# A transformer block with routed experts: new order of the attention step, projections in two half contractions, gate rows by way of DRAM

## The chip, the cores and the metric

One NeuronCore of a Trainium2 chip runs the whole kernel. Its engines are TensorE (PE), VectorE (DVE), ScalarE (ACT), GpSimd (POOL) and SyncE (SP); each has its own queue of instructions, and they wait for each other through semaphores. The metric is the device time of one launch in microseconds, here 251.62 us (median of 3 runs, 251.06 to 252.21).

## What is computed

The reference, cut to what matters. There are 8 batches of 512 tokens with 128 features.

```python
mod = (silu(c) @ wmod)                      # per batch: sa, ca, ga, sb, cb, gb, 128 numbers each
ga = sign(ga) * max(|ga|, 0.25); gb likewise
h = layernorm(x) * (1 + ca) + sa
xh = h.reshape(B, T, 8, 16)                 # feature = d * 16 + head
q = einsum('btqh,qdh->btdh', xh, w_q); k, v likewise        # within one head only
q, k = rope(q), rope(k)                     # pairs of features (2i, 2i+1), angle by position
y = softmax(causal(q @ k.T / sqrt(128))) @ v
x = x + ga * y
h = layernorm(x) * (1 + cb) + sb
shared = (silu(h @ gate) * (h @ up)) @ down
expert = argmax(h @ router); score = sigmoid(max(h @ router))
routed = expert's own gate, up and down on h * score        # 32 experts of 128 -> 256 -> 128
out = x + gb * (shared + routed)
```

A head holds the features with one index modulo 16, so a feature of even index depends on features of even index alone, and one of odd index on odd ones alone. RoPE then mixes the pairs (2i, 2i+1).

## The kernel before, in words

The 8 batches go through a software pipeline written out by hand: each engine has a function `step(b)`, called for b = -2 to 7, in which it works on batch b+2 or b+1 (layer norm, projections), b (scores), b-1 (softmax times values), b-2 and b-3 (router, shared expert) and b-4 (scatter of rows to DRAM). A `drain` finishes the last batches. Then VectorE sorts the tokens by expert from counts (`sort`), and the second half of the kernel runs 37 blocks of 128 rows through the experts. That half is not touched.

What sets the order of the work around the change:

- **Start.** SyncE issues the loads one after the other (lines 475 to 491): c, wmod, x of batch 0, the attention weights, the constant table, `sel`, the angles, the router, x of batches 1 to 7, the shared expert; after them a blank fill of `sorted_rows` and the experts' weights. TensorE makes the modulation (lines 690, 693). VectorE makes the gate rows of all batches on 8 partitions (lines 1365 to 1373), then the masked weights (lines 1379 to 1387), then normalises batch 0 (line 1401). TensorE spreads the gate rows over all 128 partitions with selector matmuls (`gate_rows_of`, line 704), and ScalarE copies them out (lines 1085, 1086).
- **Layer norm.** VectorE takes `bn_stats` and `bn_aggr` (`statistics`, lines 1334, 1338), GpSimd the power -0.5 (`rstd_of`, line 592), VectorE normalises (line 1401), TensorE transposes (lines 735, 794), ScalarE applies scale and shift (line 1098). `statistics(b + 2, 0)` is the last thing in VectorE's step, for b = -1 to 5.
- **Projections.** `project(b, n)`, line 743, is one fp32 matmul with 128 rows of contraction and 512 columns, for n = 0 to 3: q, q with its pairs swapped, k, k with its pairs swapped. VectorE multiplies each by the cosines or the sines (`rope_part`, line 1413), GpSimd adds two and two (`rotate`, line 614). In TensorE's step n = 0, 1 and 2 of batch b+1 stand late in step b and n = 3 early in step b+1. V has its own matmuls (`project_values`, line 750), with weights that GpSimd multiplies by the gate row (`value_weights`, line 603).
- **Scores and softmax**: lines 764 and 766 (TensorE), 1421 (VectorE row maximum), 1109 (ScalarE exponential), 773 and 1127 (transposes and their copies), 786 (values), 1427 and 1430 (`attention_out`).
- **Router and shared expert**: `route` line 804, `choose` lines 1438 to 1448, `rank` lines 818 and 820, `ranks_out` lines 1461 to 1477, `score_of` lines 1454 and 1456, `shared_up` line 832, `shared_tanh` line 1172, `shared_act` lines 1487 and 1494, `shared_down` line 852, `shared_out` lines 1510 and 1513. For batches 0 to 4 `shared_out` multiplies the result by the gate on VectorE and adds it; for batches 5 to 7 (`GATED`) the down weights are multiplied by the gate ahead of time on GpSimd.
- **PSUM banks.** Two banks for transposes (`T_USES`), two for projections, V and the shared expert (`Q_USES`), two for scores, one for attention output and one for router and ranks. A use of a bank waits for the use before it to be read out.

## Time and profile before

| | us |
|---|---|
| median of 3 runs | 251.62 |
| profiled execution, its own time | 252.57 |
| its span, first to last instruction | 250.8 |
| TensorE busy | 225.2 (90%) |
| VectorE busy | 180.1 (72%) |
| GpSimd busy | 116.2 (46%) |
| ScalarE busy | 110.6 (44%) |

The busy times are averages over stages that differ, so they are read by stage. The profile gives for each group of instructions its line, the mean duration of one and what ended the idle time ahead of it. An fp32 matmul shows as two records of TensorE. The granted clock is in parts of full speed. The order of the stages: start to 34.8 us, the attention steps to 150.1, their drain and the sort to 179.7, the experts to the end.

### The profile page before, as it was taken

The page shows a single profiled execution, that of the slowest core. Times are in us where ns is not written, and L with a number is a line of the kernel's source. Part 1 is how long each engine was busy: PE and PEld are TensorE (multiplying, and loading weights), DVE is VectorE, ACT ScalarE, POOL GpSimd, SP SyncE. Part 2 cuts the span into 40 slices and gives each one's busy share as a digit, 9 for nine tenths or more (in the row PEclk, how much of TensorE's full clock was granted, in tenths as well). Part 3 has the DMA queues.
Part 4 walks back from the last instruction along what each step waited for, and adds up shares of the span by engine and source line. Part 5 has one row for each costly group of instructions (what it writes and reads, how often), then busy time and mean ns, then how long its engine had stood idle before and what let it go on. Part 6 is the DMA issues. An engine that isn't in the chain of part 4 may idle for free.

```text
span 250.8 us, 5202 instructions
## 1 busy us (share of the span) xinstructions
PE 225.2 (90%) x1561; PEld 179.2 (71%) x1561; DVE 180.1 (72%) x639; ACT 110.6 (44%) x312; POOL 116.2 (46%) x139
## 2 busy tenths in 40 slices
PE   0689999999999999999999999888789999999930
PEld 0434767787977977868968879775389999997510
DVE  2734388989999999999988889886526656655430
ACT  2035453545436247147246272550056766665410
POOL 1322244344133267266353486847106676757460
PEclk9998699999999999999999999999999999999995
DMA  6999999999800002002011394223585676664210
GB/s 145 308 329 359 350 246 354 348 334 295 277 2 3 1 34 96 0 33 97 0 64 66 110 309 170 91 100 128 169 236 148 184 204 172 205 205 124 68 30 13
DMA packets 30973, 40.16 MB, mean 160 GB/s; under 512 B 3929, under 2 KB 26080, under 8 KB 30936
## 3 DMA queue, kind: packets, MB, share of 16 engines
q1 hardware_dynamic: 27704, 31.31, 43.1%
q0 software_dynamic: 3232, 8.41, 9.3%
q8 instruction: 16, 0.26, 0.5%
q14 instruction: 21, 0.17, 0.2%
HBM read 24.80 MB, written 16.22 MB: 164 GB/s over the span
## 4 chain that ended last, share of the span: by engine, by line
PE 58%; DVE 11%; issue 11%; DMA 6%; POOL 4%; SPq 4%; ACT 3%; ACTq 0%; POOLq 0%; DVEq 0%
PE bank L743 12%; PE bank L832 8%; PE bank L786 7%; PE bank L764 6%; PE bank L852 5%; POOL out L677 4%; DMA out<-tok 3%; PE bank L773 3%; PE bank L750 3%; SPq L547 3%; PE bank L804 2%; PE bank L704 2%; DMA w_gu<-in_L_wmod 1%; PE bank L794 1%; DMA tok<-sorted_rows 1%
## 5 line engine op out<-in xcount | busy, mean ns | idle before, releaser
L677 POOL DMA_INDIRECT out<-tok x37 | 36.5, 988 | 31.1 <-DVE tok L1682 19.7
L614 POOL TENSOR_TENSOR arena<-arena 128x512 f32<-128x512 f32 x16 | 20.3, 1267 | 46.7 <-issue 36.9
L628 POOL DMA_INDIRECT sorted_rows<-tok,pos_all x32 | 32.0, 1002 | 11.3 <-issue 8.1
L743 PE MATMUL bank<-arena,late 128*128 128x512 f32 x64 | 35.5, 664 | 1.2 <-ACT arena L1098 0.9
L1017 PE MATMUL bank<-tok,w_gu 128*128 128x128 f32 x256 | 33.9, 276 | 0.9 <-ACT tok L1304 0.9
L832 PE MATMUL bank<-late 128*128 128x256 f32 x128 | 32.7, 380 | 0.0
L1017 PEld LDWEIGHTS bank<-tok,w_gu 128*128 128x128 f32 x256 | 31.1, 192 | 1.3 <-ACT tok L1304 0.8
L1671 DVE TENSOR_TENSOR tok<-tok,bank 128x256 f32<-128x256 f32 x37 | 15.6, 421 | 22.9 <-PE bank L1049 11.6
L1413 DVE TENSOR_TENSOR arena<-bank,tab 128x512 f32<-128x512 f32 x32 | 21.7, 678 | 7.2 <-PE bank L743 7.1
L786 PEld LDWEIGHTS bank<-arena 128*128 128x128 f32 x160 | 21.3, 191 | 7.2 <-issue 6.5
L764 PE MATMUL bank<-arena 128*128 128x128 f32 (+3 forms) x64 | 23.7, 456 | 0.3 <-ACT arena L1109 0.3
L832 PEld LDWEIGHTS bank<-late 128*128 128x128 f32 x128 | 22.0, 191 | 1.7
L1309 ACT ACTIVATE tok<-bank 128x256 f32<-128x256 f32 x37 | 14.2, 384 | 18.0 <-PE bank L1017 13.3
L786 PE MATMUL bank<-arena 128*128 128x128 f32 x160 | 21.8, 275 | 0.0
L1127 ACT COPY arena<-bank 128x128 f32<-128x128 f32 (+3 forms) x32 | 13.7, 431 | 15.4 <-PE bank L773 15.4
L1109 ACT ACTIVATE arena<-bank,neg_max 128x128 f32<-128x128 f32 (+3 forms) x32 | 16.9, 529 | 7.9 <-DVE neg_max L1421 7.8
L1049 PE MATMUL bank<-arena,tok 128*128 128x128 f32 x128 | 19.7, 277 | 0.0
L1421 DVE TENSOR_REDUCE neg_max<-bank 128x1 f32<-128x128 f32 (+3 forms) x32 | 15.4, 483 | 4.0 <-PE bank L766 4.0
L743 PEld LDWEIGHTS bank<-arena,late 128*128 128x128 f32 x64 | 11.3, 206 | 9.3 <-issue 4.0
L1172 ACT ACTIVATE late<-bank 128x256 f32<-128x256 f32 x28 | 10.7, 383 | 15.5 <-PE bank L832 15.4
L1049 PEld LDWEIGHTS bank<-arena,tok 128*128 128x128 f32 x128 | 16.9, 192 | 0.8 <-issue 0.8
L592 POOL TENSOR_TENSOR rstd<-var_eps,minus_half 128x4 f32<-128x4 f32 x16 | 16.6, 1040 | 1.3
(166 smaller groups left out, 438.6 us busy)
## 6 DMA issues: line engine op xcount, KB each, us to landing
sorted_rows<-w_gu SPq DMA_DIRECT2D x1, 6352.5 KB, 24.9
tok<-sorted_rows SPq DMA_DIRECT2D x32, 192.5 KB, 3.2
w_gu<-in_L_ffn_routed_gate_w SPq DMA_DIRECT2D x4, 1024.0 KB, 13.2
w_gu<-in_L_ffn_routed_up_w SPq DMA_DIRECT2D x4, 1024.0 KB, 11.8
tok<-in_L_attn_x SPq DMA_DIRECT2D x8, 256.0 KB, 5.3
sorted_rows<-sorted_rows SPq DMA_DIRECT2D x20, 48.1 KB
tok<-sorted_rows SPq DMA_DIRECT2D x20, 48.1 KB
out<-tok POOLq DMA_INDIRECT x37
```

Of the source, the lines that this page charges most:

```text
L592: nc.gpsimd.tensor_tensor(rstd[:, n], var_eps[:, n], minus_half[:, :], ALU.pow).then_inc(rstd_done, 1)
L614: nc.gpsimd.tensor_tensor(qkt[:, b.k % 2, m], rope_parts[:, 2 * m], rope_parts[:, 2 * m + 1], ALU.add).then_inc(rot_done, 1)
L628: nc.gpsimd.indirect_dma_start(out=sorted_rows, out_offset=bass.IndirectOffsetOnAxis(ap=pos_all[:, b.k, j:j + 1], axis=0), in_=tok[:, b.k, ...
L677: nc.gpsimd.indirect_dma_start(out=out_rows, out_offset=bass.IndirectOffsetOnAxis(ap=rows_in[:, o.k % RING, C_NUM:C_NUM + 1].bitcast(I32), ...
L743: nc.tensor.matmul(to[:, :], w_qk[:, n], ht[:, b.k % 2], start=True, stop=True).then_inc(full, 1)
L764: nc.tensor.matmul(BS[j % 2][:, 0:(j + 1) * P], qkt[:, b.k % 2, 0, j * P:(j + 1) * P], qkt[:, b.k % 2, 1, 0:(j + 1) * P], start=True, stop ...
L786: last = nc.tensor.matmul(BY[:, j * D:(j + 1) * D], probs_t[:, j % 2, k], values_of[:, b.k % 2, k], start=(k == 0), stop=(k == j))
L832: last = nc.tensor.matmul(to[:, gu * T // 2:(gu + 1) * T // 2], w_sgu[:, gu, ch * P:(ch + 1) * P], ht2[:, b.k % 2, half * T // 2:(half + 1 ...
L1017: last = nc.tensor.matmul(to[:, n * P:(n + 1) * P], w_gu[:, b.k, n * P:(n + 1) * P], rows_t[:, b.k % 2], start=True, stop=True)
L1049: last = nc.tensor.matmul(RD[b.k % 2][:, 0:D], r_act_t[:, b.k % 3, ch], w_down[:, b.k, ch], start=(ch == 0), stop=(ch == FC - 1))
L1109: nc.scalar.activation(probs[:, j % 2, 0:(j + 1) * P], BS[j % 2][:, 0:(j + 1) * P], ACT.Exp, bias=neg_max[:, j:j + 1], scale=1.0, accum_ou ...
L1413: V.tensor_tensor(rope_parts[:, n], BQ[bk][:, :], sines if n % 2 else cosines, ALU.mult).then_inc(q_out[bk], 1)
```

## The change

- The two projections of q are one product of the even features and one of the odd features, each a contraction over 64 rows, and so for k. The normalised rows are written with even features first, so `ht` has the even ones on partitions 0 to 63 and the odd ones on 64 to 127. `project(b, n)` issues four matmuls of 64 rows and 256 columns, which alternate between the two row halves and between two banks. VectorE still makes four products of 512 columns.
- All four projections of a batch stand together in step b-1; the order within the step is new on all engines, and all seven banks share one table of uses.
- First statistics: batches 0 and 1 at the start, 2 and 3 in step 0, 4 in step 1, 5 and 6 in step 2, 7 in step 3. None in steps 4 to 7.
- At the start VectorE normalises batch 0 before it makes the weights and the gates. Gate rows go to DRAM (`gates`, 8 rows of 1 KB) from ScalarE's queue, then come back to all partitions: one load for the V gates (512 KB), and four on SyncE's queue for the gates of the output (512 KB each). The selector matmuls and their copies are gone. SyncE's blank fill and the experts' weights are issued behind the four loads.
- ScalarE's exponential of c waits for c alone; half of each attention weight is loaded from ScalarE's queue.
- The down weights are multiplied by the gate on GpSimd for every batch, and `shared_out` is one addition. The sigmoid is tanh and identity on ScalarE instead of two small VectorE operations. `choose` and `ranks_out` work in PSUM, with one copy more (`counts`).

```diff
+def step_uses(b):
+    return [
+        ("p2", b - 1, 1), ("p3", b - 1, 2), ("s0", b - 2, 3), ("down", b - 3, 1), ("n1", b + 1, 2), ("pv", b, 1),
+        ("p0", b, 0), ("q0", b + 1, 2), ("q1", b + 1, 3), ("k0", b + 1, 0), ("k1", b + 1, 1), ("s1", b - 2, 2),
+        ("h2", b - 2, 3), ("p1", b, 0), ("n2", b - 1, 1), ("s2", b - 2, 2), ("s3", b - 2, 0)]
...
+        def load_weight_rows(engine, m):
+            for n, w in enumerate((w_q, w_k, w_v)):
+                engine.dma_start(w_rep[m * HALF:(m + 1) * HALF, n],
+                                 w.rearrange("q d h -> q (d h)").unsqueeze(1).broadcast_to([HEAD_D, HEADS // 2, D])
+                                 ).then_inc(s_weights, 16)
...
+            load_x(0)
+            load_x(1)
+            rows_2i = table.rearrange("(i two) n -> two i n", two=2)
+            sp.dma_start(tab[:, 0:C_HEAD], table[:, 0:C_HEAD]).then_inc(s_table, 16)
+            sp.dma_start(tab[:, C_HEAD:C_COS], rows_2i[:, :, C_HEAD:C_COS]).then_inc(s_table, 16)
+            load_weight_rows(sp, 0)
+            sp.dma_start(tab[0:HALF, C_COS:C_REV], rows_2i[0, :, C_COS:C_REV]).then_inc(s_angles, 16)
+            sp.dma_start(tab[HALF:P, C_COS:C_SIN], rows_2i[1, :, C_SIN:C_REV]).then_inc(s_angles, 16)
+            sp.dma_start(tab[HALF:P, C_SIN:C_REV], rows_2i[1, :, C_COS:C_SIN]).then_inc(s_angles, 16)
+            sp.dma_start(tab[:, C_REV:], table[:, C_REV:]).then_inc(s_angles, 16)
             sp.dma_start(w_router[:, :], gate_w).then_inc(s_router, 16)
-            for b in range(1, NB):
-                sp.dma_start(tok[:, b, :, C_BASE:C_BASE + D], x_tok[:, b]).then_inc(s_x[1], 16)
+            for b in range(2, NB):
...
+            sp.wait_ge(gates_kept, 16)
+            for j in range(TILES):
+                sp.dma_start(tok[:, :, j, C_GATE:C_GATE + D], gates[:, D:2 * D].unsqueeze(0).broadcast_to([P, NB, D])
+                             ).then_inc(rows_out_done, 16)
...
+            def gate_down(b, dest):
+                if b.k == 0:
+                    pool.wait_ge(s_shared_w, 48)
+                    pool.wait_ge(rows_out_done, 16 * TILES)
+                elif b.k < GATED:
+                    bk, before = place_of("down", b + -1)
+                    pool.wait_ge(b_full[bk], before + 1)
+                nc.gpsimd.tensor_tensor(dest.rearrange("p (c n) -> p c n", c=FC), w_sd[:, :, :],
+                                        tok[:, b.k, 0:1, C_GATE:C_GATE + D].broadcast_to([P, FC, D]), ALU.mult
+                                        ).then_inc(sd_gated, 1)
...
+                if b.k == -2:
+                    casts()
+                if b.k == -1:
+                    rotate(At(0), 0)
+                    rotate(At(0), 1)
+                    value_weights(At(0))
+                    return
                 if in_range(b + -4, NB):
                     scatter(b + -4, 0)
-                if in_range(b + 2, NB):
-                    rstd_of(b + 2, 0)
+                if in_range(b + -2, GATED):
+                    gate_down(b + -2, w_sd_now[:, :])
+                if in_range(b + 1, NB):
+                    value_weights(b + 1)
...
+                if b.k == 0 and n == 0:
+                    pe.wait_ge(w_made, 4)
                 if n == 0:
                     read_out("n1", b)
-                to, full = product_bank(f"p{n}", b)
-                nc.tensor.matmul(to[:, :], w_qk[:, n], ht[:, b.k % 2], start=True, stop=True).then_inc(full, 1)
+                banks = [bank_for(PROJECTED[2 * n + m], b) for m in range(2)]
+                for part in range(2):
+                    cols = slice(part * T // 2, (part + 1) * T // 2)
+                    for m, (to, full) in enumerate(banks):
+                        rows = slice(m * HALF, (m + 1) * HALF)
+                        last = nc.tensor.matmul(to[:, cols], w_qk[rows, n], ht[rows, b.k % 2, cols], start=True, stop=True)
+                        if part:
+                            last.then_inc(full, 1)
...
                     probs_turned(b + -1, 3)
                 if in_range(b, NB):
-                    project(b, 3)
+                    scores(b, 0)
                 if in_range(b + -1, NB):
                     values(b + -1, 2)
                     values(b + -1, 3)
                 if in_range(b, NB):
-                    project_values(b)
+                    scores(b, 1)
+                if in_range(b + -2, NB):
+                    shared_up(b + -2, 0)
                 if in_range(b + -3, NB):
                     shared_down(b + -3)
+                if in_range(b + -2, NB):
+                    rank(b + -2)
                 if in_range(b + 1, NB):
                     normed_t(b + 1)
-                if in_range(b + -2, NB):
-                    shared_up(b + -2, 0)
                 if in_range(b, NB):
-                    scores(b, 0)
-                if in_range(b + -2, NB):
-                    rank(b + -2)
-                if in_range(b, NB):
-                    scores(b, 1)
+                    scores(b, 2)
+                    project_values(b)
+                    probs_turned(b, 0)
                 if in_range(b + 1, NB):
                     project(b + 1, 0)
                     project(b + 1, 1)
-                if in_range(b, NB):
-                    scores(b, 2)
-                    probs_turned(b, 0)
                 if in_range(b + -2, NB):
-                    rows_again(b + -2)
                     shared_up(b + -2, 1)
                 if in_range(b, NB):
                     scores(b, 3)
-                    probs_turned(b, 1)
-                if in_range(b + 1, NB):
-                    project(b + 1, 2)
+                if in_range(b + -2, NB):
+                    rows_again(b + -2)
                 if in_range(b, NB):
                     values(b, 0)
-                if in_range(b + -2, NB):
-                    shared_up(b + -2, 2)
+                    probs_turned(b, 1)
                 if in_range(b + -1, NB):
                     second_t(b + -1)
                 if in_range(b + -2, NB):
+                    shared_up(b + -2, 2)
                     shared_up(b + -2, 3)
...
+            load_weight_rows(act, 1)
+            act.wait_ge(s_c, 16)
             nc.scalar.activation(c_exp[:, :], c_cols[:, :], ACT.Exp, scale=-1.0).then_inc(c_exp_done, 1)
-            def gates_out(n):
-                act.wait_ge(rows_full, n + 1)
-                both = BS[n % 2][:, :].rearrange("p (b g d) -> p b g d", b=2, g=2)
-                nc.scalar.copy(gate_rows[:, 2 * n:2 * n + 2], both[:, :, 0]).then_inc(value_gates, 1)
-                nc.scalar.copy(tok[:, 2 * n:2 * n + 2, :, C_GATE:C_GATE + D],
-                               both[:, :, 1:2].broadcast_to([P, 2, TILES, D])).then_inc(rows_out_done, 1)
+            def gates_out():
+                act.wait_ge(g_step, G_STEPS)
+                act.dma_start(gates, g_rows[:, :]).then_inc(gates_kept, 16)
+                act.wait_ge(gates_kept, 16)
+                act.dma_start(gate_rows[:, :, :], gates[:, 0:D].unsqueeze(0).broadcast_to([P, NB, D])
+                              ).then_inc(value_gates, 16)
...
+            def score_of(b):
                 act.wait_ge(top_done, b.count(1, 1))
-                nc.scalar.activation(top_exp[:, b.k % 2], top_logit[:, b.k % 2], ACT.Exp, scale=-1.0).then_inc(sig_exp, 1)
+                if b.k == 0:
+                    act.wait_ge(consts_made, CONSTS)
+                nc.scalar.activation(top_exp[:, b.k % 2], top_logit[:, b.k % 2], ACT.Tanh, scale=0.5).then_inc(sig_tanh, 1)
+                act.wait_ge(sig_tanh, b.count(1, 1))
+                nc.scalar.activation(score[:, b.k % 2], top_exp[:, b.k % 2], ACT.Identity, bias=half_col[:, :], scale=0.5
+                                     ).then_inc(score_done, 1)
...
-            statistics(At(0), 0, early=True)
+            statistics(At(0), 0)
+            statistics(At(1), 0)
...
+            def weights_made():
+                dve.wait_ge(s_weights, 16 * 6)
+                dve.wait_ge(s_table, 32)
+                head = tab[:, C_HEAD:C_HEAD + D]
+                for n, scale in ((0, GAMMA), (1, 1.0)):
+                    for m in range(2):
+                        rows = slice(m * HALF, (m + 1) * HALF)
+                        V.scalar_tensor_tensor(out=w_qk[rows, n].rearrange("p (twice i) -> p twice i", twice=2),
+                                               in0=halves(w_rep[rows, n])[:, m:m + 1].broadcast_to([HALF, 2, HALF]), scalar=scale,
+                                               in1=halves(head[rows])[:, m:m + 1].broadcast_to([HALF, 2, HALF]),
+                                               op0=ALU.mult, op1=ALU.mult).then_inc(w_made, 1)
...
-                    dest = normed2[:, j] if n else normed[:, b.k % 2, j]
-                    last = V.tensor_scalar(dest, tok[:, b.k, j, C_BASE:C_BASE + D], mean_var[:, n, j, 0:1], rstd[:, n, j:j + 1],
+                    dest = normed2[:, j] if n else normed[:, b.k % 2, j].rearrange("p (two i) -> p i two", two=2)
+                    of = tok[:, b.k, j, C_BASE:C_BASE + D]
+                    last = V.tensor_scalar(dest, of if n else of.rearrange("p (i two) -> p i two", two=2),
+                                           mean_var_of(b, n)[:, j, 0:1], rstd[:, n, j:j + 1],
...
-            def shared_out(b):
-                bk, before = product_of("down", b)
-                dve.wait_ge(q_full[bk], before + 1)
-                shared = BQ[bk][:, :].rearrange("p (j d) -> p j d", j=TILES)
-                V.tensor_tensor(shared, shared, tok[:, b.k, :, C_GATE:C_GATE + D], ALU.mult).then_inc(gated, 1)
-                dve.wait_ge(gated, b.count(1, 1))
-                base = tok[:, b.k, :, C_BASE:C_BASE + D]
-                V.tensor_tensor(base, base, shared, ALU.add).then_inc(q_out[bk], 1)
+                shared = BANK[bk][:, first * D:end * D].rearrange("p (j d) -> p j d", d=D)
+                V.tensor_tensor(base, base, shared, ALU.add).then_inc(b_out[bk], 1)
             def step(b):
-                if in_range(b, NB):
-                    rope_part(b, 0)
                 if in_range(b + -2, NB):
                     normalise(b + -2, 1)
                 if in_range(b + -1, NB):
                     row_max(b + -1, 2)
                 if in_range(b, NB):
-                    rope_part(b, 1)
+                    for n in range(len(PROJECTED)):
+                        rope_part(b, n)
                 if in_range(b + -3, NB):
-                    score_of(b + -3)
                     shared_act(b + -3, 1)
                 if in_range(b + -1, NB):
                     row_max(b + -1, 3)
-                if in_range(b, NB):
-                    rope_part(b, 2)
                 if in_range(b + -3, NB):
                     ranks_out(b + -3)
+                    shared_act(b + -3, 2)
+                    shared_act(b + -3, 3)
                 if in_range(b + 1, NB):
                     normalise(b + 1, 0)
-                if in_range(b + -3, NB):
-                    shared_act(b + -3, 2)
-                    shared_act(b + -3, 3)
+                if b.k == 2:
+                    statistics(At(5), 0)
+                if in_range(b, NB):
+                    row_max(b, 0)
+                if b.k == 0:
+                    statistics(At(2), 0)
                 if in_range(b + -2, NB):
                     choose(b + -2)
-                if in_range(b, NB):
-                    rope_part(b, 3)
+                if b.k in (1, 2, 3):
+                    statistics(At({1: 4, 2: 6, 3: 7}[b.k]), 0)
                 if in_range(b + -1, NB):
                     attention_out(b + -1)
                     statistics(b + -1, 1)
                 if in_range(b + -3, NB):
-                    shared_out(b + -3)
-                if in_range(b, NB):
-                    row_max(b, 0)
+                    gated_out(b + -3, "down", 0, TILES)
                 if in_range(b + -2, NB):
                     shared_act(b + -2, 0)
                 if in_range(b, NB):
                     row_max(b, 1)
-                if in_range(b + 2, NB):
-                    statistics(b + 2, 0)
+                if b.k == 0:
+                    statistics(At(3), 0)
```

## Rows read from the trace of the kernel before

**Rows 1.** The page: busy time, share and instructions of each engine.

```profile
PE 225.2 (90%) x1561; PEld 179.2 (71%) x1561; DVE 180.1 (72%) x639; ACT 110.6 (44%) x312; POOL 116.2 (46%) x139
```

**Rows 2.** Windows: length, then busy us of PE, PEld, DVE, ACT, POOL; clock; DMA.

```profile
24.00:28.00 4.00, 4.00 (x13) 2.76 (x13) 0.69 (x1) 1.29 (x2) 0.85 (x1) 0.50 1.06 360
46.50:62.90 16.40, 16.27 (x102) 12.60 (x101) 14.89 (x56) 9.00 (x25) 6.64 (x9) 1.00 1.07 322
62.90:80.85 17.95, 17.95 (x118) 14.41 (x117) 17.14 (x62) 8.50 (x25) 5.49 (x7) 1.00 0.29 95
80.85:98.90 18.05, 18.05 (x119) 14.58 (x119) 17.21 (x60) 8.73 (x26) 9.61 (x11) 1.00 0.10 35
134.80:150.10 15.30, 15.03 (x108) 12.79 (x107) 13.38 (x42) 7.60 (x25) 8.07 (x10) 1.00 0.59 172
```

**Rows 3.** Timeline of VectorE in one step: start, us, line, operation.

```profile
98.97 1.12 DVE L1401 TENSOR_SCALAR arena<-tok,mean_var,rstd 128x128 f32<-128x128 f32 x4
...
106.33 0.70 DVE L1510 TENSOR_TENSOR bank<-bank,tok 128x512 f32<-128x512 f32 x1
...
109.24 0.86 DVE L1334 BATCH_NORM_STATS2 stats<-tok 128x6 f32<-128x128 f32 x4
...
110.43 0.66 DVE L1413 TENSOR_TENSOR arena<-bank,tab 128x512 f32<-128x512 f32 x1
...
113.09 0.16 DVE L1454 TENSOR_SCALAR top_den<-top_exp 128x4 f32<-128x4 f32 x1
...
113.38 0.39 DVE L1487 SCALAR_TENSOR_TENSOR late<-late,bank 128x256 f32<-128x256 f32 x1
...
116.83 1.12 DVE L1401 TENSOR_SCALAR arena<-tok,mean_var,rstd 128x128 f32<-128x128 f32 x4
```

**Rows 4.** The chain of waits, step from 62.9: start, us, line, records.

```profile
72.56 1.77 PE bank L743 x4
...
77.59 0.86 PE bank L743 x2
...
82.90 0.90 PE bank L743 x2
```

**Rows 5.** Timeline of TensorE, first overflow block: matmuls of 32 output columns.

```profile
228.69 0.27 PE L985 MATMUL bank<-tab,tok 128*128 128x128 f32 x1
228.89 0.40 PE L1025 MATMUL bank<-w_gu,tok 128*32 x1
228.89 0.42 PE L1025 MATMUL bank<-arena,tok 128*32 128x256 f32 x3
...
229.89 0.71 PE L1049 MATMUL bank<-arena,tok 128*128 128x128 f32 x4
```

**Rows 6.** Timeline of the start, all engines; brackets: idle time before, releaser.

```profile
8.82 0.40 DVE L1365 TENSOR_SCALAR g_sign<-bank 8x256 f32<-8x256 f32 x1
...
10.35 0.41 DVE L1373 SCALAR_TENSOR_TENSOR g_rows<-g_sign,g_abs 8x256 f32<-8x256 f32 x1
...
11.68 1.11 DVE L1401 TENSOR_SCALAR arena<-tok,mean_var,rstd 128x128 f32<-128x128 f32 x4
...
14.96 5.25 PE L743 MATMUL bank<-arena,late 128*128 128x512 f32 x6 [0.93 <-ACT arena L1098]
...
19.61 1.26 POOL L614 TENSOR_TENSOR arena<-arena 128x512 f32<-128x512 f32 x1 [0.84 <-DVE arena L1413]
...
26.07 1.92 PE L750 MATMUL bank<-late,arena 128*128 128x128 f32 x8
...
34.76 0.83 PE L786 MATMUL bank<-arena 128*128 128x128 f32 x6
```

**Rows 7.** DMA issues: count, KB each, median us from issue to landing.

```profile
w_gu<-in_L_ffn_routed_gate_w SPq DMA_DIRECT2D x4, 1024.0 KB, 13.2
tok<-in_L_attn_x SPq DMA_DIRECT2D x8, 256.0 KB, 5.3
...
late<-in_L_ffn_shared_down_w SPq DMA_DIRECT2D x1, 128.0 KB, 4.2
```

480 lines of the change are left out of this document (214 added, 266 removed).

## The prediction

> **What bounds the kernel now.** I read the page first: TensorE is busy for 225.2 us of the 250.8 us span and VectorE for 180.1 us [rows 1]. An average hides the stages, so the windows come next. In the step from 80.85 to 98.90 us TensorE is busy for all of its 18.05 us, in the one before for all of 17.95 us, and VectorE for about 17.2 us in each [rows 2]. The rest of VectorE's time is small: its timeline of one full step, from one normalisation of rows to the same one a step later, takes 116.83 - 98.97 = 17.86 us [rows 3]. So both engines are full there, and a step gets shorter only if both get work taken off. The chain of waits runs over TensorE's lines in such a step, the projections of line 743 among them [rows 4]. The last step (134.80 to 150.10) is TensorE's too, 15.03 of 15.30 us [rows 2]. The start, up to 34.8 us, is a chain of handoffs [rows 6]. GpSimd's 116.2 us and ScalarE's 110.6 us leave both with room [rows 1].
>
> **Projections on TensorE.** The step from 62.9 us has three entries of line 743 in its chain: 1.77, 0.86 and 0.90 us, 3.53 us together for eight records of 512 columns, 0.43 us each when nothing is waited for (0.86 / 2) [rows 4]. The change issues eight matmuls of 256 columns, so 16 records of half that, 0.215 us. One after the other they are 16 x 0.215 = 3.44 us: nothing gained. If the two row halves run side by side they are 1.72 us, and as a matmul's second record has to follow its own first one, the two halves run one record apart, 0.22 us more: 1.94 us. No row shows two row halves of the array at once. The nearest row is the other way of dividing it: line 1025, 128 rows into 32 output columns, starts four matmuls at the same 228.89 us, and the next full one (line 1049) starts at 229.89 us [rows 5]. That is 16 records of 256 columns in 1.00 us against 16 x 0.215 = 3.44 us, so dividing the array does work. Ideal would be 0.86 us, so entering and leaving costs about 0.14 us; I take 0.2. The bounds are 3.44 + 0.2 = 3.64 us (no overlap) and 1.72 us (full overlap, free switches). I take 1.94 + 0.2 = 2.14 us, since the nearest row shows overlap nearly in full. The gain is 3.53 - 2.14 = 1.4 us a step.
>
> The Trainium skill (TensorEngine Tiling (Array Packing), Key Properties) says that changing the tiling mode drains TensorE; the trace agrees as far as 0.14 us around line 1025 goes. Its page TensorE: Matmul & The Clock Gate (Part 3) gives 3.07 times for four row tiles, 77% of the ideal. By that figure a step's projections would be an estimated 1.72 / 0.77 + 0.2 = 2.4 us, and the time below 2 us longer; no run here shows row tiles yet.
>
> **VectorE in a step.** From the full 17.86 us go: the first statistics of one batch (line 1334 at 109.24 to the next work at 110.43 us: 1.19 us), the gate multiplication of line 1510 (0.70 us), and the two operations of the score (113.09 to 113.38: 0.29 us) [rows 3]. A copy of 32 counts comes on top; the nearest row is the 0.16 us of line 1454, and no more than 0.3 us. Steps 4 to 7 are then 17.86 - 2.18 + 0.2 = 15.9 us, below TensorE's 18.05 - 1.4 = 16.65 us. Step 3 keeps one batch of statistics: 17.1 us, and VectorE sets its end. Step 2 takes two batches, but has nothing of batch b-3 yet: TensorE had 16.27 us of work in it and VectorE 14.89 us [rows 2], so 14.89 + 1.19 = 16.1 us at most; a part of that spills over from neighbouring steps. I take 15.0 to 16.1, and 1.2 us as gained. The strided reads of the normalisation (four of 0.28 us in 1.12 us [rows 3]) cost between nothing and the double; I take nothing, because the operation handles as many elements, and 1.1 us a step is the other end. VectorE's 0.75 us of slack covers most of that in steps 4 to 7; in step 3 it would show.
>
> **What is moved.** The gate multiplication of the down weights goes to GpSimd, 0.7 us or less a step, beside at most 9.6 us of work in 18 us [rows 2]; covered. The scores' tanh and identity add 0.2 to 0.4 us to ScalarE's 8.7 us of 18 [rows 2]; covered, but ScalarE's `scaled_out` waits for them, and behind it stand the exponentials, if ScalarE gets behind. All four products of rotation now come together at the head of a step, behind row_max(b-1, 2), and two GpSimd additions of 1.26 us [rows 6] follow before `scores(b, 0)`. TensorE has values, transposes and route to do in between, about 2 us and the tail of the step before. VectorE was never late there, and stays 0.75 us ahead a step; that is thin.
>
> **Steps, summed.** Step 1: 1.4. Step 2: 1.2. Step 3: 17.95 - 17.1 = 0.85. Steps 4, 5, 6: 1.4 each, 4.2. Step 7 has no projection left and had one of four: 0.9 [rows 4]. Together 8.55 us. In the drain the score leaves VectorE's queue three times, of which I count 0.3 us in all.
>
> **The start.** Now the gates come first: 8.82 to 10.76 us on VectorE, the normalisation comes at 11.68, the first projection at 14.96; the six records there take 5.25 us, 0.875 each and not 0.43, so TensorE is at its lower level (1.2 GHz) [rows 6]; it had stood idle before. At 24 to 28 us the granted clock is 0.50 again [rows 2]. V's first matmuls come at 26.07, and step 1 starts at 34.76 us [rows 6]. After the change: the modulation is out at about 8.5 us (exp no longer waits for wmod, two small matmuls more), normalisation to 9.7, weights to 10.8, gates to 12.7 (the same 1.94 us). Projections of batch 0 begin at about 12 and end at about 15.5 at the lower clock; four multiplications and two additions of 1.26 us, and scores(0, 0) starts at 18.5. Then the new wait: `project_values(0)` stands behind scores(0, 2) and needs the gate rows, and everything of TensorE is queued behind it. The write to DRAM is priced by the shared down weights, 4.2 us to landing, the read by the loads of x, 5.3 us [rows 7], as they ran beside the same backlog; with two issues of 0.4 us the rows are there at 12.7 + 0.4 + 4.2 + 0.4 + 5.3 = 23.0, the V weights at 23.5. Bounds: half of each (18.5 us, then rotation is last), and twice 13.2 us, the landing time of the 1 MB loads in a full queue [rows 7], 39 us. Behind it in step 0 come V 0.9, the projections 1.9, scores(0, 3) 1.0, and transposes and values 0.7: 4.5 us at full clock, 9 at the lower one. I take 6.3, as part will be at either level. Step 1 starts at 29.8 instead of 34.8: 5.0 us.
>
> The sum against the profiled execution's 252.57 us: 252.57 - 8.55 - 0.3 - 5.0 = 238.7. The median of the runs stands 0.95 us below that execution, so 237.7 us. The experts' half is unchanged, and the later loads have over 100 us of room: DMA has fallen to a share of 0.10 to 0.29 from 63 to 99 us [rows 2].
>
> **Rivals.**
> - *Row halves run one after the other.* For it: no row shows them together. Against: rows 5. TensorE's step is 18.05 + 0.1; the start still gives 5 less 1.7 for slow projections. Step 7 keeps its 0.9, as its projection moved ahead, but that is paid in step 0. 251.6 - 3.5 = 248 us. Chance 0.12.
> - *VectorE and the handoffs set the step, not TensorE.* Row maximum, four products and GpSimd's sums are now one chain, and strided reads may cost up to 1.1 us. Steps 3 to 6 would stay at about 17.2: 3.2 us instead of 5.05, steps 1 and 2 give 1 less. 241 us with the start as forecast. Chance 0.12.
> - *The start gives its full gain*: the gate rows at 19 and the clock up at once: 4 us more, 234 us. Chance 0.08.
> - *Slower: the gate rows come late.* This is the one step with a new wait ahead of all of TensorE's work. It decides when they land later than about 35 us: V's matmuls were at 26.07, plus 8.85 us gained elsewhere. At twice 13.2 us they land at 39, V starts at 39.5: 251.6 + 13.4 - 8.85 = 256 us. For it: the DMA share stands at 1.06 at 24 us [rows 2] and in a full queue 1 MB took 13.2 us. Against: the blank fill and the experts' loads, which filled it, are now issued behind the gate loads. Chance 0.08, of which 0.02 falls within 0.5%. The Trainium skill (DMA: Bandwidth & Descriptors, Issuing engines are not separate DMA queues) says that DMAs of all issuing engines share the same 16 DMA engines and interleave, so ScalarE's queue is no way around a backlog; how long that is, the trace after will show.
>
> **How the numbers follow.** Forecast 0.60, the four rivals 0.40. The range leaves out the serial case (0.12) and the late gates (0.08), and takes in 241 and 234 with the bounds of the unknown costs on them (full overlap, 0.2 us a step and more; strided reads; 2.4 us of the skill's figure): 231 to 246. About 0.5% (1.3 us) is what a measurement of this kernel can tell from no change. Faster: 0.60 + 0.12 + 0.08 + 0.10 of the serial case = 0.90. Same: 0.02 + 0.02 = 0.04. Slower: 0.06.
>
> **What would show it.** Right: steps 4 to 6 of 16.4 to 16.9 us with TensorE full and VectorE at 15 to 16; a batch's 16 projection records over 1.9 to 2.2 us, with starts of the two halves in pairs; V's first matmuls at 21 to 25 us, waiting for GpSimd and behind it the DMA; step 1 at 28 to 31.5 us. Wrong: 3.4 us of projections a step; TensorE idle ahead of the first scores of a step, with GpSimd's sum as the releaser; steps 4 to 6 over 17; V's first matmuls after 30 us.

## The result, and the profile after

The changed kernel takes 247.96 us (median of 4 runs, 247.73 to 248.99) where the kernel before takes 251.92 us beside it (4 runs, 251.06 to 252.61). The ratio is 0.9881, with a 95% interval of 0.9833 to 0.9929: 4 us faster, not 14. It lies outside the predicted range. Ratios and intervals here are taken over fast runs alone, those within 1.5% of the fastest of their kernel. Its profiled execution took 247.88 us, the span is 246.1 us. The page after, against [rows 1]:

```profile
PE 210.4 (86%) x1613; PEld 177.2 (72%) x1613; DVE 182.2 (74%) x625; ACT 106.2 (43%) x312; POOL 119.2 (48%) x144
```

TensorE lost 14.8 us of busy time, but the span only 4.7. VectorE has fewer operations (625 for 639) and is busy for longer: some of its operations are drawn out. Up to 180 us its long ones take 7.8 us more than the median of their group, and 1.7 us before (counting those over by 0.2 us).

To see where, I take the steps from the first routing matmul (line 852, before 804) of one to that of the next. The windows of the steps 2 to 7 of the changed kernel (length; then busy time of PE, PEld, DVE, ACT, POOL; clock; DMA):

```profile
46.91:63.64 16.73, 14.92 (x110) 12.62 (x108) 15.19 (x61) 8.41 (x26) 6.04 (x8) 1.00 1.09 340
63.64:80.53 16.89, 16.77 (x125) 14.30 (x124) 16.09 (x60) 8.52 (x26) 6.12 (x8) 1.00 1.01 307
80.53:97.10 16.57, 16.57 (x126) 14.30 (x125) 15.47 (x48) 8.53 (x26) 9.35 (x12) 1.00 0.11 40
97.10:114.04 16.94, 16.72 (x126) 14.38 (x124) 16.29 (x50) 8.52 (x26) 9.89 (x12) 1.00 0.12 45
114.04:132.05 18.01, 16.79 (x125) 14.38 (x124) 17.28 (x56) 8.52 (x26) 10.28 (x12) 1.00 0.13 48
132.05:146.75 14.70, 14.37 (x105) 12.36 (x104) 12.84 (x42) 7.70 (x25) 7.27 (x9) 1.00 0.38 106
```

TensorE fills step 4 and nearly fills 3 and 5. In step 2 it idles for 1.8 us, in step 6 for 1.2. The clock stands at 1.00 in all of them, so a lower clock is no part of these lengths. With the same cut in the trace before (in us, gained and forecast too):

| stretch | before | after | gained | forecast |
|---|---|---|---|---|
| start, to step 1's first values | 34.76 | 33.23 | 1.5 | 5.0 |
| step 1, from there to the routing | 12.67 | 13.68 | -1.0 | 1.4 |
| step 2 | 16.10 | 16.73 | -0.6 | 1.2 |
| step 3 | 17.92 | 16.89 | 1.0 | 0.85 |
| steps 4, 5, 6 | 17.85, 18.26, 17.85 | 16.57, 16.94, 18.01 | 2.4 | 4.2 |
| step 7 | 15.28 | 14.70 | 0.6 | 0.9 |
| the rest, to the end of the span | 100.11 | 99.35 | 0.8 | 0.3 |
| sum | 250.8 | 246.1 | 4.7 | 13.85 |

Step 5 of the kernel before is a long one in this profile: 18.26 us, where the kernel before without one multiplication (below) has 17.85. So 0.4 us of the gain in steps 4 to 6 is not there against that run, which may be chance or the missing multiplication. Some expectations below use another cut, from the values matmuls of one step to those of the next; by it step 1 is 12.2 us and step 2 17.45 us.

**The start.** From its timeline after, against [rows 6]: start, us, engine, line, operation; in brackets the idle time before and what ended it.

```profile
12.08 3.78 PE L787 MATMUL bank<-arena,late 64*128 64x256 f32 x16 [1.03 <-DVE w_v_full L1414]
...
18.70 0.77 PE L807 MATMUL bank<-arena 128*128 128x128 f32 x2 [2.85 <-POOL arena L645]
...
25.43 2.08 PE L796 MATMUL bank<-late,arena 128*128 128x128 f32 x8 [2.55 <-POOL late L634]
...
27.65 3.51 PE L787 MATMUL bank<-arena,late 64*128 64x256 f32 x16
...
33.23 0.71 PE L832 MATMUL bank<-arena 128*128 128x128 f32 x4 [0.46 <-ACT arena L1169]
```

The first scores come at 18.70 us (forecast 18.5). Then TensorE stands still for 2.55 us until GpSimd has made the V weights, and GpSimd waited for the gate rows:

```profile
24.92 0.45 POOL L634 TENSOR_TENSOR late<-w_v_full,late 128x128 f32<-128x128 f32 x1 [6.37 <-DMA late<-gates]
```

The list of DMA issues has that read at 6.2 us:

```profile
late<-gates ACTq DMA_DIRECT2D x1, 512.0 KB, 6.2
```

Behind it, the 16 records of the projections take 3.51 us, and in later steps 2.00. In these later steps the records of the two row halves start in pairs, 7 ns apart, and the next pair 0.21 us behind.

**Step 1.** Three engines in its timeline:

```profile
39.29 2.00 PE L787 MATMUL bank<-arena,late 64*128 64x256 f32 x16
...
39.76 1.04 POOL L623 TENSOR_TENSOR rstd<-var_eps,minus_half 128x4 f32<-128x4 f32 x1
...
40.84 1.12 DVE L1448 TENSOR_SCALAR late<-tok,mean_var,rstd 128x128 f32<-128x128 f32 x4 [1.16 <-POOL rstd L623]
...
42.34 2.47 DVE L1461 TENSOR_TENSOR arena<-bank,tab 128x512 f32<-128x512 f32 x4
...
44.36 0.41 PE L816 MATMUL bank<-tab,arena 128*128 128x128 f32 x2 [1.69 <-DVE arena L1461]
```

VectorE waits for GpSimd's root, its rotations stand behind that, and TensorE waits 1.69 us for the third of them: the transposes p1 use the bank of k0 in the new table. **Step 2** has a wait of its own, beside one of 0.80 us for a rotation at L880:

```profile
50.39 0.86 DVE L1372 BATCH_NORM_STATS2 stats<-tok 128x6 f32<-128x128 f32 x4
...
54.55 0.42 DVE L1535 SCALAR_TENSOR_TENSOR late<-late,bank 128x256 f32<-128x256 f32 x1
...
55.12 2.00 PE L787 MATMUL bank<-arena,late 64*128 64x256 f32 x16 [1.01 <-DVE late L1535]
```

**Before step 6** one small VectorE operation has become long:

```profile
112.12 0.29 DVE L1509 TENSOR_REDUCE rank_own<-own_rank 128x4 f32<-128x128 f32 x1
...
112.44 1.99 DVE L1512 TENSOR_SCALAR past_first<-rank_own 128x4 f32<-128x4 f32 x1
...
113.12 1.27 POOL L645 TENSOR_TENSOR arena<-arena 128x512 f32<-128x512 f32 x1
...
115.76 0.63 PE L816 MATMUL bank<-tab,arena 128*128 128x128 f32 x4 [0.74 <-DVE late L1535]
```

L1512 works on four elements a partition; in steps 2 and 3 it takes 0.17 us. Here it ends with GpSimd's sum, and the shared expert's read-out L1535 behind it is late for TensorE. One step earlier it took 1.47 us, one and two steps later 0.30 and 0.60. In the trace before, the same operation never passed 0.21 us:

```profile
98.49 0.17 DVE L1471 TENSOR_SCALAR past_first<-rank_own 128x4 f32<-128x4 f32 x1
```

One other operation with its inputs in SBUF was held there, beside three products of GpSimd; its median is 0.29 us:

```profile
148.54 1.88 POOL L657 TENSOR_TENSOR arena<-late,tok 128x256 f32<-128x256 f32 x3
148.75 1.18 DVE L1465 TENSOR_TENSOR own_rank<-ranks,onehot 128x128 f32<-128x128 f32 x1
```

In the chain of waits after, L1512 stands on the path:

```profile
112.44 2.00 DVE past_first L1512
116.31 1.16 DVE arena L1448 x4
```

### The profile page after: what moved, and what is told of

Its sections match the earlier page's. It is cut to its first block, busy times and chain, and to the rows that moved or that the text cites. A ratio compares the mean times of both kernels' runs of the same rounds, so it can differ in the third digit from the quotient of the medians.

```text
span 246.1 us, 5334 instructions
## 1 busy us (share of the span) xinstructions
PE 210.4 (86%) x1613; PEld 177.2 (72%) x1613; DVE 182.2 (74%) x625; ACT 106.2 (43%) x312; POOL 119.2 (48%) x144
## 4 chain that ended last, share of the span: by engine, by line
PE 63%; DVE 17%; issue 8%; POOL 3%; DMA 2%; SPq 2%; ACT 1%; ACTq 0%; POOLq 0%; DVEq 0%
PE bank L1057 11%; PE bank L880 9%; PE bank L832 6%; PE bank L1089 6%; PE bank L787 5%; PE bank L807 5%; PE bank L903 5%; PE bank L816 3%; DVE arena L1461 2%; PE bank L796 2%; PE bank L1065 2%; PE bank L852 2%; DMA w_gu<-in_L_attn_w_v 2%; DVE tok L1478 2%; DVE stats L1372 2%
## 5 line engine op out<-in xcount | busy, mean ns | idle before, releaser
L880 PE MATMUL bank<-late 128*128 128x256 f32 x128 | 32.6, 387 | 1.3 <-DVE arena L1461 1.3
L621 POOL TENSOR_SCALAR var_eps<-mean_var 128x4 f32<-128x4 f32 x16 | 3.6, 227 | 58.3 <-DVE mean_var L1376 58.3
L807 PE MATMUL bank<-arena 128*128 128x128 f32 (+3 forms) x64 | 24.4, 467 | 3.2 <-POOL arena L645 2.8
L880 PEld LDWEIGHTS bank<-late 128*128 128x128 f32 x128 | 21.9, 190 | 6.5 <-DVE arena L1461 3.1
L1461 DVE TENSOR_TENSOR arena<-bank,tab 128x512 f32<-128x512 f32 x32 | 20.0, 681 | 7.6 <-PE bank L787 7.3
L832 PE MATMUL bank<-arena 128*128 128x128 f32 x160 | 22.7, 279 | 0.5 <-ACT arena L1169 0.5
L832 PEld LDWEIGHTS bank<-arena 128*128 128x128 f32 x160 | 20.3, 191 | 2.0 <-ACT arena L1169 0.9
L787 PE MATMUL bank<-arena,late 64*128 64x256 f32 x128 | 19.3, 449 | 2.0 <-DVE w_v_full L1414 1.0
L1169 ACT COPY arena<-bank 128x128 f32<-128x128 f32 (+3 forms) x32 | 13.7, 430 | 11.5 <-PE bank L816 11.5
L787 PEld LDWEIGHTS bank<-arena,late 64*128 64x128 f32 x128 | 14.1, 221 | 5.5 <-issue 2.4
```

The lines of the kernel that those rows point to most:

```text
L787: last = nc.tensor.matmul(to[:, cols], w_qk[rows, n], ht[rows, b.k % 2, cols], start=True, stop=True)
L807: nc.tensor.matmul(BS[j % 2][:, 0:(j + 1) * P], qkt[:, b.k % 2, 0, j * P:(j + 1) * P], qkt[:, b.k % 2, 1, 0:(j + 1) * P], start=True, stop ...
L832: last = nc.tensor.matmul(BY[:, j * D:(j + 1) * D], probs_t[:, j % 2, k], values_of[:, b.k % 2, k], start=(k == 0), stop=(k == j))
L880: last = nc.tensor.matmul(to[:, gu * T // 2:(gu + 1) * T // 2], w_sgu[:, gu, ch * P:(ch + 1) * P], ht2[:, b.k % 2, half * T // 2:(half + 1 ...
L1461: V.tensor_tensor(rope_parts[:, n], BANK[bk][:, :], sines if n % 2 else cosines, ALU.mult).then_inc(b_out[bk], 1)
```

## The experiments

The edits are to the changed kernel unless said otherwise. Ratios are to the kernel before, run beside each on the same chip; its median was 251.9 to 252.4 us.

**Row halves after one another.**

```diff
-  last = nc.tensor.matmul(to[:, cols], w_qk[rows, n], ht[rows, b.k % 2, cols], start=True, stop=True)
+  last = nc.tensor.matmul(to[:, cols], w_qk[0:HALF, n], ht[0:HALF, b.k % 2, cols], start=True, stop=True)
```

> The changed kernel with both half contractions on the same 64 rows (partitions 0 to 63 for both; the odd features are left out of q and k, so scores and routing change, and only the steps up to 145 us are compared). Theory (the row halves run side by side): a batch's 16 records take 3.5 us in place of 2.0, steps 3 to 5 grow from 16.6-16.9 us to 18.0-18.4, and the whole gets 6 to 9 us slower. Rival (the halves hardly overlap, the gain in the steps came from VectorE's shorter queue): 16 records stay within 0.3 us and the steps too.

Measured: the 16 records take 3.72 us,

```profile
76.52 3.72 PE L787 MATMUL bank<-arena,late 64*128 64x256 f32 x16
```

and steps 3 to 6 take 18.59, 18.29, 18.28 and 18.29 us, not 16.89, 16.57, 16.94, 18.01. (The whole, 305 us, says nothing, as the routing changed.) The overlap of the two row halves is real and worth 1.7 us where TensorE sets the step (1.3 in step 5 and 0.3 in step 6, where VectorE holds the changed kernel up). The change's main idea holds.

**One batch of statistics a step** (4 in step 2, 5, 6 and 7 in steps 3, 4 and 5).

```diff
-  if b.k == 2:
-      statistics(At(5), 0)
...
-  if b.k in (1, 2, 3):
-      statistics(At({1: 4, 2: 6, 3: 7}[b.k]), 0)
+  if b.k in (2, 3, 4, 5):
+      statistics(At(b.k + 2), 0)
```

> The changed kernel with first statistics of one batch in each of steps 2 to 5 (batches 4 to 7), none in step 1, in place of one, two and one in steps 1 to 3. Theory (VectorE's queue set step 2): step 2 falls from 17.45 us by about 1.2, step 1 by 0.3 at most, steps 4 and 5 grow by 0 to 0.6 each, as VectorE had 0.8 to 1.1 us free there; the whole 0.5 to 1.5 us faster. Rival (step 2 is set by waits for handoffs, not by the amount of VectorE's work): step 2 stays within 0.3 us, the whole the same or up to 1 us slower.

Measured: ratio 0.9901 (0.9859 to 0.9943). Step 2 stayed at 16.73 us and the wait of 1.01 us at L787 with it; steps 3 to 6 were 17.01, 16.90, 18.39 and 18.08. One batch still stood at the same place in step 2, and what went had filled idle time. Step 5 got 1.45 us longer: L1518, held for 1.89 us just ahead of it, makes TensorE wait 0.73 us, and V's matmuls wait another 0.73 us for L1544, which stands behind the added statistics.

```profile
96.70 1.89 DVE L1518 TENSOR_TENSOR pos_all<-past_first,rank_own 128x4 int32<-128x4 f32 x1
```

The whole is no better than the changed kernel. Step 2 was left open.

**The V gate of batch 0 left out.**

```diff
-  pool.wait_ge(value_gates, 16)
   if b.k == 0:
       pool.wait_ge(w_made, 5)
+      nc.gpsimd.tensor_copy(w_value[:, 0], w_v_full[:, :]).then_inc(wv_ready, 1)
+      return
+  pool.wait_ge(value_gates, 16)
```

> The changed kernel with the V weights of batch 0 copied without the gate (its gate is left out), so nothing in step 0 waits for the gate rows. Theory (the gate rows' way by DRAM cost the start): V's first matmuls start at about 22.9 us in place of 25.4, step 1 starts 1.5 to 2.5 us earlier, the whole 1.5 to 2.5 us faster. Rival (the next wait takes its place: VectorE's products, GpSimd's sums and TensorE's lower clock): step 1 starts less than 1 us earlier.

Measured: ratio 0.9718 (0.9639 to 0.9797). V starts at 23.04 us, the projections behind it take 2.00 us and not 3.51, and step 1 starts at 28.99 us, 4.2 us earlier. So the wait costs twice: 2.4 us itself, and 1.8 us through TensorE's speed behind it. That is more than the 1.5 to 2.5 us expected. But step 2 took 18.21 us: the granted clock was 0.50 from 43 to 47 us, and 1.5 us went back.

**TensorE kept busy at the start.**

```diff
+  pe.wait_ge(g_step, 2)
+  for _ in range(3):
+      nc.tensor.matmul(BY[:, 0:3 * P], ident, tab[:, 0:3 * P], start=True, stop=True)
```

and three more ahead of `project_values(0)`.

> The changed kernel with six matmuls of 384 columns more on TensorE, unread, in the two waits of step 0 (three ahead of the first scores, three ahead of V's first matmuls). Theory (the projections of batch 1, 3.5 us in place of 2.0, and V's matmuls, 2.1 in place of 1.1, paid for TensorE's lower clock): with TensorE busy through the waits they take 2.0 to 2.6 and 1.1 to 1.5 us, and step 1 starts 1 to 2.5 us earlier. Rival (the added matmuls only delay what stands behind them, the clock stays low): 3.5 us stays, step 1 the same or up to 1.5 us later.

Measured: 249.2 us (246.69 to 251.56). V starts at 25.43 as before. Its matmuls take 1.16 us and not 2.08, but the projections still 3.40, and step 1 starts at 32.34, 0.9 us earlier. V's matmuls also took 1.16 us in the run with the statistics at the start, which has no added matmuls, so even this gain isn't shown to be theirs. Later the clock falls all the same (0.64 from 43 to 47 us). The theory fell for the projections, and the whole gained nothing.

**Places made on GpSimd** (L1512, L1515, L1518 moved).

```diff
+  pool.wait_ge(rank_step, b.count(RANK_STEPS, 5))
+  g.tensor_scalar(past_first[:, :], rank_own[:, :], float(P), float(CAP - P), ALU.is_ge, ALU.mult)
...
-  V.tensor_scalar(past_first[:, :], rank_own[:, :], float(P), float(CAP - P), ALU.is_ge, ALU.mult
```

> The last three operations of a batch's places (L1512, L1515, L1518, on tiles of 128x4 elements) run on GpSimd, five small operations a batch there, and first has two buffers; all else as in the changed kernel. In its trace such an operation takes 170 to 240 ns on VectorE, but where GpSimd holds a weight product (L645) beside it 1465 and 1989 ns. Theory, VectorE is held by GpSimd's operations and steps 5 and 6 pay for it: with the three gone, step 5 falls from 16.9 to at most 16.3 us and step 6 from 18.0 to 16.5 us, and the whole by 1.5 to 3 us, to some 245.5. Rival, step 6 is long by VectorE's sheer work (the three cost 0.65 us where nothing holds them): step 6 falls by 0.6 us and the whole by 0.5 to 1 us. Second rival, the hold passes to whatever VectorE does beside GpSimd (another operation is held instead), or GpSimd's five operations delay its rotations: no change or slower.

Measured: ratio 1.002 (0.9982 to 1.0059). The second rival came true: the hold passed to the next operation beside GpSimd's sum, the normalisation (1.28 and 1.17 us for one of its four, where 0.39 is usual). In step 6:

```profile
114.74 1.28 POOL L647 TENSOR_TENSOR arena<-arena 128x512 f32<-128x512 f32 x1
...
115.00 1.94 DVE L1468 TENSOR_SCALAR arena<-tok,mean_var,rstd 128x128 f32<-128x128 f32 x4
```

Step 6 fell by 0.8, step 5 rose by 0.4, and the last scatter moved from 170.95 to 174.80 us, as much as the span grew (246.1 to 249.9). That GpSimd's additional work put it off is the nearest reading; no run took it apart.

**Statistics of batches 4 to 7 at the start.**

```diff
+  if b.k == 1:
+      for k in range(4, NB):
+          statistics(At(k), 0)
   if in_range(b, NB):
       for n in range(len(PROJECTED)):
           rope_part(b, n)
```

Their old places in steps 1 to 3 are empty.

> The first statistics of batches 4 to 7, which the changed kernel takes one by one in its later steps, all stand ahead of the rotations of batch 1, where VectorE is idle for 6.3 us (23.5 to 29.8 us) in the changed kernel; they are 4 x 1.5 us. Theory, step 2 is long (17.45 us where 16.4 were there before the change) because VectorE is full from 48.7 to 62.8 us: step 2 falls by 1.0 us or a little more, steps 3 and 4 by up to 0.3 us, step 1 starts within 0.4 us of 33.2; the whole 1 to 1.5 us less. Rival, step 2 is long because of the hand-overs between TensorE and VectorE at the matmuls that share a bank, not VectorE's sum: step 2 stays within 0.3 us. If the statistics do not fit in the idle time, step 1 starts later by as much as they exceed it.

Measured: 247.31 us, ratio 0.9789 (0.9738 to 0.9841). Step 3 fell by 0.32 us as expected. Step 2 took 18.41 us, but with the clock at 0.50 from 47 to 52 us, so it decides nothing on the statistics at full clock.

**Rotations ahead of the normalisation in steps 1 and 2.**

```diff
+  late = b.k in (2, 3)
-  if in_range(b + -2, NB):
+  if in_range(b + -2, NB) and not late:
       normalise(b + -2, 1)
...
           rope_part(b, n)
+  if late:
+      normalise(b + -2, 1)
```

> In steps 1 and 2 VectorE takes the row maximum and the four rotations ahead of the normalisation of the second layer norm, which in the changed kernel stands ahead of them and waits for GpSimd's reciprocal root (1.16 us in step 1, 0.38 us in step 2). Theory, this wait holds the rotations behind it and through the shared bank the keys' projection (p1 waited 1.69 us for VectorE's L1461): that wait of TensorE falls to 0.3 us or less and step 1 from 12.2 to 11.2 us, step 2 by 0.3 us. Rival, the time is then lost at the next matmuls that want the normalised rows (h2 and the shared expert's): step 1 stays within 0.3 us.

Measured: ratio 0.9917 (0.9885 to 0.995); step 1 took 14.5 us to its routing and not 13.7, and step 2 19.44 us, with the clock at 0.50 from 48 to 54 us. The wait at L816 is gone, but a longer one stands at L840: what the rival named, though it cost 0.8 us where the rival allowed 0.3. Its cause is the same hold: beside GpSimd's sums the four normalisations take 2.74 us and not 1.12.

```profile
42.26 2.48 POOL L645 TENSOR_TENSOR arena<-arena 128x512 f32<-128x512 f32 x2
42.60 2.74 DVE L1448 TENSOR_SCALAR late<-tok,mean_var,rstd 128x128 f32<-128x128 f32 x4
...
45.39 0.66 PE L840 MATMUL bank<-tab,late 128*128 128x128 f32 x4 [2.76 <-DVE late L1448]
```

**Gates first, token reads behind them.**

```diff
-  sp.wait_ge(gates_kept, 16)
+  sp.wait_ge(value_gates, 16)
...
-  weights_made()
   gates_made()
+  weights_made()
```

(The first is SyncE's; the other two are VectorE's, which makes the gates and weights, not ScalarE.)

> ScalarE makes the gates ahead of the other weights' work in its list, and SyncE starts the reads of the token rows after the gate rows have landed, not after they were written, so that nothing of its queue stands beside the gate rows' read. Theory, the start is bound by when the gate rows are in every partition (24.9 us by GpSimd's product, of which 18.6 to 24.5 us is the read with the token loads beside it): values of batch 0 start 1.5 to 3 us earlier (22.5 to 24 us, not 25.4), the projections of batch 1 too, and step 1 starts 1 to 2.5 us before 33.2 us; the whole 1 to 2 us less. Rival, the read takes as long alone, or the weights that were put behind the gates become the late ones: values of batch 0 start within 0.5 us of 25.4 and the whole stays or grows.

Measured: 245.39 us, ratio 0.973 (0.9658 to 0.9801). The V weights are made at 22.23 us, V starts at 23.00 without a wait, step 1 at 28.63 us. What was forecast for the start is to be had, though by another order. Both parts of the edit show in the trace: the read of the gate rows is issued at 16.95 us and not 18.61, and takes 5.2 us and not 6.2, as SyncE's four reads no longer run beside it. But:

```profile
39.92 0.41 PE L816 MATMUL bank<-tab,arena 128*128 128x128 f32 x2 [1.69 <-DVE arena L1461]
40.52 0.72 PE L840 MATMUL bank<-tab,late 128*128 128x128 f32 x4 [0.19 <-DVE arena L1461]
41.03 1.07 PE L832 MATMUL bank<-arena 128*128 128x128 f32 x4
```

Behind the idle 1.69 us the four values matmuls take 1.07 us, and 0.61 in the changed kernel's profile; step 2 takes 18.21 us.

**The changed kernel again**, unedited.

> The changed kernel as it is, as the reference for the others on the same chip. Every theory: within 1% of 248.0 us, ratio to the kernel before 0.983 to 0.993. If the granted clock of TensorE falls in step 1 or 2 (43 to 53 us) in this profile and not in the first one, the steps there are up to 2.5 us longer, and the later steps stay at 16.6 to 17.0 us.

Measured: six runs, 244.46 to 249.63 us, median 248.36, beside 252.09 of the kernel before; the ratio, 0.9794 (0.9719 to 0.9869), rests on two of the six. The one at 244.46 had a mean clock of 0.986, four of the others 0.957 to 0.960. The profiled one, 248.25 us, had 0.66 from 43 to 47 us; its steps 1 and 2 take 14.45 and 16.84 us, 0.9 us more than in the first profile. So the fall costs something, but the mean clock doesn't order the times: in the four runs of the result 0.986 went with 247.88 us and 0.964 with 247.73. What made 244.46 us isn't shown, as that run has no profile.

**Gates first, statistics spread.**

```diff
+  if b.k == 1:
+      statistics(At(4), 0)
   if in_range(b, NB):
       for n in range(len(PROJECTED)):
           rope_part(b, n)
...
-  if b.k == 2:
+  if b.k == 1:
       statistics(At(5), 0)
```

and 6 and 7 in steps 2 and 3.

> Gates made ahead of the other weights and token reads behind the landed gate rows, as in the run before (0.973), and the first statistics spread: batch 4's ahead of the rotations of batch 1, batch 5's in step 1, 6's in step 2, 7's in step 3, so that step 2 has one batch less. Theory, VectorE's sum sets step 2: route to route it falls by 0.5 to 1.2 us against the kernel with the gates alone at the same clock, the whole is 243.5 to 245 us. Rival, batch 4's 1.5 us ahead of the rotations delay step 1 by as much as they save later: 245 to 246.5 us, no gain over the gates alone.

Measured: 244.45 us, ratio 0.9694 (0.9638 to 0.9749), within the spread of the gates alone. The whole is what the theory gave, but its mechanism did not show: step 2 stayed at 18.21 us at the same low clock, and step 1 started 1.3 us later, as the rival said. At the low clock step 2 took 18.21 us with two batches of statistics in it, 18.21 with one, and 18.41 with none: there it isn't VectorE's statistics that set it.

**The kernel before, without a VectorE multiplication.**

```diff
-  V.tensor_tensor(shared, shared, tok[:, b.k, :, C_GATE:C_GATE + D], ALU.mult).then_inc(gated, 1)
-  dve.wait_ge(gated, b.count(1, 1))
```

> The kernel before, with the gate multiplication of the shared expert's output (VectorE, 0.70 us a batch) left out; the output lacks the gate. Theory, TensorE alone sets the steps there (it was busy for all of 17.95 and 18.05 us): the steps stay within 0.2 us and the whole within 0.5% of 252. Rival, VectorE sets them as much (17.86 us of work a step): steps 3 to 6 fall by 0.5 to 0.7 us each and the whole by 2 to 3 us.

Measured: ratio 0.9999 (0.9966 to 1.0032). VectorE's work in a step of the kernel before fell from 17.01 to 16.34 us, and the step stayed at 17.85 us. VectorE's last 0.7 us did not set those steps; TensorE was busy for all of them. The output lacks the gate.

**Plain order in the first normalisation.**

```diff
-  dest = normed2[:, j] if n else normed[:, b.k % 2, j].rearrange("p (two i) -> p i two", two=2)
+  dest = normed2[:, j] if n else normed[:, b.k % 2, j]
```

> The changed kernel with the first normalisation in plain order, not strided: q and k are then computed from columns in another order than their weights have (the output is off, and the routing of rows changes with it, so only the steps are compared and not the whole). Theory, the strided form costs little: the operation takes 342 to 350 ns and not 393, which is 0.2 us a step of VectorE's time, and steps 3 to 5 stay within 0.2 us of 16.6 to 16.9. Rival, it is what uses up VectorE's lead: steps 1, 2 and 6 fall by 0.5 us or more.

Measured, in a single run: 341 ns for 393 (medians), and steps 3 to 6 of 16.89, 16.57, 16.98 and 18.03 us, as they were. The strided form costs nothing that shows. Steps 1 and 2 (13.99 and 18.42 us) had the low clock and tell nothing.

**Ranks in PSUM.**

```diff
-  rank_own = sb("rank_own", [P, TILES])
+  rank_own = BR[:, R0 + (TILES + 1) * E:R0 + (TILES + 1) * E + TILES]
+  past_ps = BR[:, R0 + (TILES + 1) * E + TILES:R0 + (TILES + 1) * E + 2 * TILES]
...
-  pe.wait_ge(rank_step, b.count(RANK_STEPS, 4 - RANK_STEPS))
+  pe.wait_ge(pos_done, b.k)
...
-  V.tensor_scalar(past_first[:, :], rank_own[:, :], float(P), float(CAP - P), ALU.is_ge, ALU.mult
+  V.tensor_scalar(past_ps, rank_own, float(P), float(CAP - P), ALU.is_ge, ALU.mult
```

> The changed kernel, with a batch's own ranks and the first intermediate of its places kept in the PSUM bank of the routing, so that L1512, L1515 and L1518 each read an operand from PSUM and none reads from SBUF alone; TensorE's routing matmuls wait for the whole of the batch before. Theory, what held these operations (1465 and 1989 ns where 237 are usual, ends just behind GpSimd's sum L645) is that both operands lie in SBUF, where GpSimd works too: they take under 300 ns in every step, step 6 falls from 18.0 us by 0.8 us or more and step 5 by 0.2 us or more, the whole by 1 to 2 us. Rival, any VectorE operation at that moment is held, whatever it reads: an operation of 1.2 us or more remains and step 6 stays at 17.9 us or more.

Measured: ratio 0.9828 (0.9779 to 0.9876). The same place ahead of step 6:

```profile
111.19 0.17 DVE L1513 TENSOR_SCALAR bank<-bank 128x4 f32<-128x4 f32 x1
111.20 1.28 POOL L646 TENSOR_TENSOR arena<-arena 128x512 f32<-128x512 f32 x1
111.39 0.16 DVE L1516 SCALAR_TENSOR_TENSOR past_first<-bank,first 128x4 f32<-128x4 f32 x1
...
111.59 0.16 DVE L1519 TENSOR_TENSOR pos_all<-past_first,bank 128x4 int32<-128x4 f32 x1
```

All three run beside GpSimd's sum at their usual length, and so in all eight batches (the first of them 0.17 us each time). Step 5 is 16.56 us and step 6 17.18, 0.4 and 0.8 less. The theory holds: it is the operands in SBUF. The whole doesn't show it by itself, as its interval overlaps those of the changed kernel.

**Step 1's idle time filled.** Gates first, and:

```diff
   values(b, 0)
+  if b.k == 1:
+      for _ in range(2):
+          nc.tensor.matmul(BY[:, P:4 * P], ident, tab[:, 0:3 * P], start=True, stop=True)
   probs_turned(b, 1)
```

> The kernel with the gates first (0.973 in its call), and two more matmuls of 384 columns in step 1 ahead of the turned probabilities, in the 1.69 us in which TensorE waits for VectorE's rotation; their result is never read. Theory, TensorE's clock falls to its lower level behind that idle time (0.50 from 43 to 47 us in p_gates_first, four values matmuls 1.07 us and not 0.61), and this costs the following step 1.3 to 1.5 us (18.2 us where 16.73 us stood at full clock): the granted clock stays at 1.00 through 41 to 52 us, the step is 16.7 to 16.9 us, the whole 1 us less than the gates alone, 244 us or below. Rival, the fall comes from somewhere else (the idle times of the start, for example): the clock falls all the same and nothing is gained.

Measured: 243.25 us, ratio 0.9669 (0.9631 to 0.9707).

```profile
37.98 1.46 PE L968 MATMUL bank<-tab 128*128 128x384 f32 x4
39.83 0.41 PE L816 MATMUL bank<-tab,arena 128*128 128x128 f32 x2 [0.39 <-DVE arena L1464]
...
40.90 0.61 PE L832 MATMUL bank<-arena 128*128 128x128 f32 x4
```

TensorE idles for 0.39 us and not 1.69, the values take 0.61 us, the granted clock is 1.00 through 52 us, and step 2 takes 16.73 us. The six runs have a mean clock of 0.978 to 0.988, where the four with the gates alone had 0.962 to 0.986. Work that nobody reads took 1.5 us off step 2 in this profile. In the whole it is less certain: the interval overlaps that of the gates alone (0.9658 to 0.9801), and is clear of the next run's, which has the gates first, the idle time and the low clock.

**Normalisation between the rotations in step 1**, with the gates first.

```diff
-  if in_range(b + -2, NB):
+  if in_range(b + -2, NB) and b.k != 2:
       normalise(b + -2, 1)
...
+  if b.k == 2 and n == 2:
+      normalise(b + -2, 1)
   rope_part(b, n)
```

> The kernel with the gates first, and in step 1 alone VectorE does two of the four rotations ahead of the normalisation of batch 0's second layer norm and two behind it, so that neither the rotations wait for GpSimd's root nor the normalised rows for all four. Theory, the order sets step 1's length: TensorE's wait of 1.69 us at L816 falls below 1 us and step 1 (12.4 us in p_gates_first, 28.63 to 41.03) by 0.5 us or more. Rival, VectorE's four normalisations are then held beside GpSimd's sum, as they were where all of them stood behind the rotations (2.74 us for four): the wait moves to L840 and step 1 is as long as before or longer.

Measured: ratio 0.9767 (0.973 to 0.9803). TensorE's wait at L816 grew to 1.94 us; step 1 took 12.7 us to its end and not 12.4. The theory that a better order within VectorE shortens step 1 fell for both orders tried.

**The three that gained, together** (gates first, step 1 filled, ranks in PSUM).

> The three edits that gained, together: gates made ahead of the other weights and token reads behind the landed gate rows, two matmuls that fill TensorE's idle time in step 1, and a batch's own ranks in PSUM. Alone against the kernel before on their chips: 0.967 for the first two, 0.983 for the third where the changed kernel has 0.979 to 0.988. Theory, they lie at different places and add: the steps route to route are 16.7, 16.9, 16.6, 16.6, 17.2, 14.7 us, the span is 240 us and the whole 242 us or less, ratio 0.957 to 0.965. Rival, the edit in PSUM gave nothing beyond the spread of the runs: ratio 0.967 or more.

Measured: 242.53 us, ratio 0.9606 (0.9566 to 0.9647), the fastest median here. The steps are those expected: 16.74, 16.89, 16.57, 16.56, 17.19, 14.70 us. But step 1 started at 30.03 us, 1.5 later than in the run beside which it was to gain, and the intervals of the two overlap. That the edits add is seen in the steps and not proved by the whole.

**No statistics in step 2**, on top of these.

```diff
-  if b.k == 2:
-      statistics(At(5), 0)
...
-  if b.k in (1, 2, 3):
-      statistics(At({1: 4, 2: 6, 3: 7}[b.k]), 0)
+  if b.k in (1, 3, 4, 5):
+      statistics(At({1: 4, 3: 5, 4: 6, 5: 7}[b.k]), 0)
```

> The same, with no first statistics at all in step 2, where the changed kernel takes two batches: batch 5's go to step 3, 6's to step 4, 7's to step 5. Theory, step 2 is long at full clock (16.73 us route to route, 16.10 before the change) because VectorE's queue is full and s0's read-out (L1535) comes late for the projections (wait of 1.01 us): that wait falls under 0.3 us and the step to 16.0 us or less, while step 4 gets up to 0.3 us longer. Rival, the statistics filled idle time of VectorE and its handovers set the step: 16.6 us or more, and the whole no better than the kernel beside it.

Measured: the wait at the projections is gone,

```profile
49.37 0.39 DVE L1532 SCALAR_TENSOR_TENSOR late<-late,bank 128x256 f32<-128x256 f32 x1
...
49.79 0.42 DVE L1539 SCALAR_TENSOR_TENSOR late<-late,bank 128x256 f32<-128x256 f32 x1
...
50.46 2.00 PE L788 MATMUL bank<-arena,late 64*128 64x256 f32 x16
```

and step 2 takes 15.56 us, 1.2 less. VectorE's statistics set it, and of the two batches the one that stands ahead of s0's read-out, as taking the other away had changed nothing. Steps 3, 4 and 5 rise to 17.01, 16.89 and 16.89 us, 0.8 in all, and the whole (242.78 us, 0.961) is no better.

## Why the prediction was wrong, point by point

- **Right: the projections.** 16 records in 2.00 us, forecast 1.94 and 0.2 of switches; the serial run took 3.72. The side-by-side run of the two halves was read correctly; its small term was not, as the halves start 7 ns apart and not one record (0.22 us). Step 4's gain (1.3 for 1.4) follows. Step 5's (1.3) comes near by luck: its 18.26 us before is 0.4 longer than its neighbours, and its 16.94 after is 0.4 longer than the 16.56 it takes without the held operation. Step 3 gained 1.0 for 0.85, but VectorE, put at 17.1 us there, had 16.1 us of work.
- **Wrong by 3.5 us: the start.** The first scores were forecast to 0.2 us. The gate rows came late three times by a little: made at 13.8 us for 12.7, the write landed at 18.6, and the read took 6.2 us for 5.3. V began at 25.43 for 23.5. Then the term "4.5 us at full clock, 9 at the lower one, I take 6.3" was 7.8: the prediction saw the new wait of TensorE and took a part at the lower level, but too little of it: V's matmuls took 2.08 us for 1.11, and the projections 3.51 for 2.00. Run c shows both terms (V at 23.04, then 5.95 us), and the run with the gates first gets step 1 to 28.63 us, under the forecast 29.8.
- **Wrong by 2.4 us: step 1.** The sentence that failed is "VectorE was never late there, and stays 0.75 us ahead a step; that is thin". It is a sum over a step. Within step 1, VectorE waits 1.16 us for a root and then has the four rotations in a row, and the new bank table makes TensorE's p1 wait for the third. A sum of busy times doesn't hold such a chain. This is read from the trace: no reordering tried took the time away, so no run shows what the step would be without it.
- **Wrong by 1.8 us: step 2.** VectorE's work there was put at 15.0 to 16.1 us and it has 15.2; the forecast took the end of the step to follow from that. But both batches of statistics were counted as if they could stand anywhere, and one stands ahead of s0's read-out, for which the projections wait. With none in it, in the fastest kernel, the step is 15.56 us.
- **Wrong by 1.8 us: steps 4 to 6**, nearly all in step 6. VectorE's slack was eaten by an operation held for 2 us. It was not in the sum. In the trace before this operation took 0.21 us at most, but a hold of over 1 us does show there once, on another operation with its inputs in SBUF, beside three products of GpSimd (L1465, 1.18 us for 0.29). The prediction did not read it. Without the hold (ranks in PSUM) step 6 is 17.2 us, still 0.6 over step 5. There three of the four normalisations take 0.62, 0.88 and 0.48 us for 0.34, and TensorE waits 0.54 us for a rotation; that these are the rest is argued and wasn't tried.
- **A reading that was too strong: "both engines are full there".** With 0.7 us less on VectorE the kernel before stayed the same, so TensorE was the bound and VectorE only became one. Whether a step would have got shorter with less on TensorE alone isn't shown: VectorE had 17.0 us of work in step 4 before, more than the 16.57 us that step takes after.
- **The rivals.** The second, VectorE and the handoffs, named the right cause for steps 1, 2 and 6, with a chance of 0.12 and a price of 3 us where the steps fell short by 6. For steps 3 to 6 it said 17.2 us each, and their mean is 17.1, though only step 6 is long; steps 1 and 2 it put at 1 us less, and they gave 4.2 less. The strided reads, its other reason, cost nothing. The first, serial row halves, gave 248 us, which is the time measured, but that is chance: its mechanism is refuted (2.00 us for 3.72).

The start is 3.5 us short and the steps 6.2; the rest gained 0.5 more than forecast, which leaves 9.15 us, the whole gap between 13.85 and 4.7. In other executions the clock comes on top. Whether it falls in steps 1 and 2 differs from one to the next (the first profile after shows 1.00 there), and where it falls step 2 takes up to 1.7 us more (18.42 for 16.73), or 2.7 where the order was changed too.

Two things stay open. Step 1 takes 13.8 us to its routing in the fastest version too (30.03 to 43.85), 2.5 us over the forecast: its waits are named, but no kernel here takes them away. And with the same start, step 1 began anywhere from 28.5 to 30.0 us.

## What to carry to other kernels

When a change takes work off the engine that sets a step, ask for each place what its next wait is, instruction by instruction, and not only whether the other engine's sum fits into the new step. A wait newly placed ahead of TensorE has to be priced twice, for its length and for the slower matmuls behind it; filling it with matmuls nobody reads can pay, if they stand in that very gap. Small VectorE operations on SBUF beside GpSimd's large ones may be held for as long as those take and longer (1.99 us beside 1.27): keep one of their operands in PSUM, which ended the hold here; moving them to GpSimd only passed it on.

## What the runs showed of the hardware that I had not expected

- A VectorE operation of 128x4 elements from SBUF to SBUF took 1465 and 1989 ns beside a GpSimd sum, 170 ns without one, and 170 ns beside one with its operand in PSUM. Moved away, the hold fell on the normalisation beside it. The Trainium skill (SBUF — State Buffer, Who interferes with whom) says that VectorE shares one pair of ports with GpSimd, that a tensor_scalar can enter a mode that takes it, that an operation with two inputs in SBUF meets GpSimd's reads there, and that whoever issues first shuts the other out for its whole instruction; the trace agrees that such an operation is shut out until the other is through, with 1.99 us for 0.17 and the reduction L1509 ahead of it at its usual 0.29. On who comes first it differs: by the record the held operation began 0.7 us ahead of GpSimd's sum of 1.27 us, and ended behind it. It began while GpSimd was in a scatter (112.10 to 113.09 us), and so did the three like it in the first profile and in run b_stats (1.47, 1.89, 2.02 us), each with a sum behind the scatter; in the kernel before, the same operation within a scatter that no sum followed took 0.17 us (at 98.49). Why the one that began first is held stays open.
- TensorE's granted clock fell to its lower level (1.2 GHz, 0.50) between 40 and 55 us, behind an idle time of 1.7 to 2.8 us in step 1, in 9 of the 13 profiles that have this idle time; in the three in which two matmuls fill it, it stayed at 2.4 GHz. With so few profiles that is a strong hint and not a proof. In the first profile after, the matmuls from 27.65 us ran at the lower speed (3.51 us for 2.00) though the windows print 1.00: its clock record begins only at 30.75 us, and where there is none 1.00 is printed. At the start, durations of like records are the safer clock.
